# The decode attention's loop begins on the first half's queries; the experts' weights are requested behind the sixth gathers

## The diff under test

ScalarE makes all eight copies of the first half's queries, and TensorE enters the loop with these. The second half's queries are turned into other banks (6 and 7), and their eight copies are made inside the steps 0 to 3 of the loop, one by VectorE and one by ScalarE in each; TensorE waits for them at step 4. The buffers of the two halves' queries are laid apart so that a half's copies fall on its own. The request for the experts' weights also waits for the sixth group of gathers.

```diff
--- before.py
+++ after.py
@@ -1386,9 +1386,10 @@
         raw_k = cut(wmid, 5120, 1024).rearrange("p (g k f) -> p g k f", g=NT, k=GRP)
         sqr_k = cut(wmid, 1024, 1024).rearrange("p (g k f) -> p g k f", g=NT, k=GRP)
         qtok = cut(wmid, 3072, 2048).rearrange("p (g f) -> p g f", g=NT)
-        raw_q = cut(work, 0, 2048).rearrange("p (g k f) -> p g k f", g=NT, k=8)
-        sqr_q = cut(work, 2048, 2048).rearrange("p (g k f) -> p g k f", g=NT, k=8)
-        turns_q = cut(work, 4096, 2048).rearrange("p (m g k f) -> p m g k f", m=4, g=4, k=8)
+        raw_q, sqr_q = (work[:, 0:8192].rearrange("p (n x) -> p n x", n=2)[:, :, i * 1024:(i + 1) * 1024]
+                        .rearrange("p n (g k f) -> p n g k f", g=4, k=8) for i in range(2))
+        turns_q = work[:, 0:8192].rearrange("p (n x) -> p n x", n=2)[:, :, 2048:4096] \
+            .rearrange("p n (m g k f) -> p n m g k f", m=4, g=4, k=8)
         turns_k = cut(work, 6144, 1024).rearrange("p (m g k f) -> p m g k f", m=4, g=4, k=GRP)
         tables = cut(wmid, 0, 1024).rearrange("p (u m g f) -> p u m g f", u=2, m=4, g=NT)
         pT = cut(wmid, 0, 1024).rearrange("p (b a q) -> p b a q", b=4, a=2)
@@ -1413,6 +1414,7 @@
 
         KIND = dict(q=(0, 8, raw_q, sqr_q, turns_q), k=(1, GRP, raw_k, sqr_k, turns_k))
         KV_AT, Q_AT = 0, 4
+        QT_BANK = ((0, 2), (6, 7))
 
         def half_of(name, n):
             u, heads, raw, sqr, turns = KIND[name]
@@ -1423,6 +1425,8 @@
                 o = qtok[:, g, :].rearrange("p g (k f) -> p g k f", k=8)
             else:
                 o = newkv[:, g, 0:P].rearrange("p g (k f) -> p g k f", k=GRP)
+            if name == "q":
+                return heads, raw[:, n], sqr[:, n], turns[:, n], ms, o, tables[:, u, :, g, :]
             return heads, raw[:, g], sqr[:, g], turns, ms, o, tables[:, u, :, g, :]
 
         def make_tables(dve):
@@ -1495,10 +1499,10 @@
                 pe.wait_ge(sem("page_v_raw"), 2)
                 for hh in range(2):
                     for g in range(4 * n, 4 * n + 4):
-                        tr = nc.tensor.transpose(ps[:, 2 * hh + n, (g % 4) * P:(g % 4 + 1) * P],
+                        tr = nc.tensor.transpose(ps[:, QT_BANK[n][hh], (g % 4) * P:(g % 4 + 1) * P],
                                                  qtok[:, g, hh * P:(hh + 1) * P], ident)
                     tr.then_inc(sem("page_qt"), 1)
-            pe.wait_ge(sem("page_qm"), 16)
+            pe.wait_ge(sem("page_qm"), 8)
             pe.wait_ge(sem("page_table"), 10 + B // 4)
             pe.wait_ge(sem("page_token"), 2)
 
@@ -1580,6 +1584,8 @@
                     turn(b - 1)
                 if b % 4 == 1 and b // 4 + 1 < B // 4:
                     keys(b // 4 + 1)
+                if b == 4:
+                    pe.wait_ge(sem("page_qm"), 16)
                 if b >= 4 and b % 4 == 0:
                     turn_last(b // 4 - 1)
                 if b == B:
@@ -1596,12 +1602,11 @@
             for name in ("k", "q"):
                 for n in range(2):
                     rotate(dve, name, n)
-            for n in range(2):
-                dve.wait_ge(sem("page_qt"), 2 * n + 1)
-                for g in range(GRP):
-                    nc.vector.tensor_scalar(qmask[:, 16 * n:16 * n + 16, g, 0, :],
-                                            ps[:, n, :].rearrange("p (b t) -> p b t", t=S),
-                                            const("quad16")[:, g:g + 1], None, ALU.mult).then_inc(sem("page_qm"), 1)
+
+            def late_queries(g):
+                dve.wait_ge(sem("page_qt"), 3)
+                nc.vector.tensor_scalar(qmask[:, 16:32, g, 0, :], ps[:, QT_BANK[1][0], :].rearrange("p (b t) -> p b t", t=S),
+                                        const("quad16")[:, g:g + 1], None, ALU.mult).then_inc(sem("page_qm"), 1)
 
             def before(b):
                 dve.wait_ge(sem("page_scores"), b + 1)
@@ -1634,6 +1639,8 @@
                     after(b - 1)
                 if b >= 2:
                     keep(b - 2)
+                if b < GRP:
+                    late_queries(b)
                 for _ in range(0 if b < 17 or b >= B else 2 if b < 21 else 1 if b == 27 else 3):
                     next(first, None)
 
@@ -1670,14 +1677,19 @@
             act.wait_ge(sem("fold_done"), 2)
             nc.scalar.activation(page_wo[:, :, D:D + NE], ps[:, 5, 0:KC * NE].rearrange("p (k e) -> p k e", k=KC), ACT.Copy)\
                 .then_inc(sem("fold_kept"), 1)
+
+            def queries(n, hh, g):
+                act.wait_ge(sem("page_qt"), 2 * n + hh + 1)
+                nc.scalar.activation(qmask[:, 16 * n:16 * n + 16, g, hh, :],
+                                     ps[:, QT_BANK[n][hh], :].rearrange("p (b t) -> p b t", t=S), ACT.Copy,
+                                     scale=const("quad16")[:, g:g + 1]).then_inc(sem("page_qm"), 1)
+
+            act.wait_ge(sem("page_rot"), 3)
+            for g in range(GRP):
+                queries(0, 0, g)
             root("q", 1)
-            act.wait_ge(sem("page_rot"), 4)
-            for n in range(2):
-                act.wait_ge(sem("page_qt"), 2 * n + 2)
-                for g in range(GRP):
-                    nc.scalar.activation(qmask[:, 16 * n:16 * n + 16, g, 1, :],
-                                         ps[:, 2 + n, :].rearrange("p (b t) -> p b t", t=S), ACT.Copy,
-                                         scale=const("quad16")[:, g:g + 1]).then_inc(sem("page_qm"), 1)
+            for g in range(GRP):
+                queries(0, 1, g)
 
             def keep_last(q4):
                 act.wait_ge(sem("page_lturned"), q4 + 1)
@@ -1722,6 +1734,8 @@
                     nc.scalar.activation(pex[:, b % 3, a, :], ps[:, 2 + b % 2, a * NKEY:(a + 1) * NKEY], ACT.Exp,
                                          bias=pst[:, b, a:a + 1], accum_out=pst[:, b, 2 + a:3 + a])\
                         .then_inc(sem("page_exp"), 1)
+                if b < GRP:
+                    queries(1, 1, b)
                 if b % 4 == 0 and b:
                     keep_last(b // 4 - 1)
                 if b == 20:
@@ -2282,6 +2296,7 @@
                              newkv[:, 4 * n:4 * n + 4, :]).then_inc(sem("page_new"), 16)
             sp.wait_ge(sem("lin_scaled"), 16)
             sp.wait_ge(sem("lin_mem"), 4)
+            sp.wait_ge(sem("overlay1"), 16 * 10)
             by_expert = wE_d.rearrange("(e p) f -> p e f", p=P)
             sp.dma_start(w_high, by_expert[:, LOW:NE + 1, :]).then_inc(sem("ld_wE"), 16)
             sp.dma_start(w_low, by_expert[:, 0:LOW, :]).then_inc(sem("ld_wE_low"), 16)
```

## The program it belongs to

```python
def _L1_cond2_ref(x, Wq, Wk, Wv, Wo, q_norm_scale, k_norm_scale, k_blocks, v_blocks, block_tables, kv_lens):
    ...
    q = _rms(q, q_norm_scale)
    k = _rms(k, k_norm_scale)
    pos = kv_lens[:, None] + jnp.arange(Tx, dtype=jnp.int32)
    q = _rope(q, pos)
    k = _rope(k, pos)
    ...
    k_blocks = k_blocks.at[blk, :, off, :].set(k.transpose(0, 2, 1, 3))
    v_blocks = v_blocks.at[blk, :, off, :].set(v.transpose(0, 2, 1, 3))
    ...
    scores = jnp.einsum('bghtd,bgsd->bghts', qg, k_all) * SCALE
    allowed = (kpos[None, None, :] <= pos[:, :, None]) & (kpos[None, None, :] > pos[:, :, None] - WINDOW)
    scores = jnp.where(allowed[:, None, None, :, :], scores, -jnp.inf)
    p = jax.nn.softmax(scores, axis=-1)
    o = jnp.einsum('bghts,bgsd->bghtd', p, v_all).reshape(Bx, H, Tx, HD)
```

## The kernel as it stood

| what | value |
|---|---|
| median of 3 runs | 540.41 us (539.81 to 545.87) |
| profiled execution, its own time | 541.05 us |
| its span in the trace | 538.9 us |
| mean granted TensorE clock, share of full speed | 0.947 |
| busy share of the span: TensorE, VectorE, ScalarE, GpSimd | 87%, 67%, 49%, 47% |

### One profiled run, no edit

The page is one execution under the profiler, slowest core; times in us unless marked ns, Lnnn a source line. Parts: engine busy times, 40 slices in busy tenths (PEclk is TensorE's granted clock), DMA queues, the critical chain, the costliest instruction groups (busy, mean ns, idle before and its releaser), DMA issues. The chain is left out here.

```text
span 538.9 us, 10845 instructions
## 1 busy us (share of the span) xinstructions
PE 467.2 (87%) x4161; PEld 359.7 (67%) x4161; DVE 362.6 (67%) x805; ACT 261.5 (49%) x583; POOL 255.2 (47%) x233
## 2 busy tenths in 40 slices
PE   2888879999899899999998788984899889799963
PEld 0576547888688778887776444573787766599952
DVE  2647657888668768886478755398688977734423
ACT  7257764343344243432467643163777763334530
POOL 5026543464355357876666300017777027336650
PEclk9799999999999999999999899895799989989995
DMA  4554737000000002222200000049211002498516
GB/s 161 207 199 186 298 143 234 0 1 1 1 0 1 1 29 69 58 60 68 91 2 3 1 1 1 1 155 393 95 28 32 5 1 99 142 320 282 159 60 234
DMA packets 23650, 51.51 MB, mean 96 GB/s; under 512 B 4216, under 2 KB 14609, under 8 KB 22448
## 3 DMA queue, kind: packets, MB, share of 16 engines
q1 hardware_dynamic: 17632, 40.62, 21.8%
q0 software_dynamic: 5968, 10.22, 6.1%
HBM read 43.99 MB, written 12.37 MB: 105 GB/s over the span
## 5 line engine op out<-in xcount | busy, mean ns | idle before, releaser
L756 PE MATMUL ps<-x_split,gate_up_split 128*128 128x512 f32 x384 | 96.4, 393 | 0.1
L756 PEld LDWEIGHTS ps<-x_split,gate_up_split 128*128 128x128 f32 x384 | 72.0, 188 | 17.2 <-issue 1.5
L2230 POOL DMA_INDIRECT wbig<-new_kv,prepi x40 | 43.8, 1096 | 66.0 <-DMA new_kv<-work 54.1
L950 POOL TENSOR_TENSOR gate_up_split<-wbig,gate_up_split 128x768 fp32r<-128x768 f32 (+1 forms) x24 | 41.5, 1731 | 52.4 <-ACT gate_up_split L888 52.3
L869 DVE TENSOR_TENSOR hidden_split<-work,hidden_split 128x512 fp32r<-128x512 f32 x34 | 37.6, 1105 | 21.7 <-ACT hidden_split L939 21.7
L939 ACT ACTIVATE hidden_split<-work 128x512 fp32r<-128x512 f32 x34 | 21.4, 630 | 49.8 <-DVE work L863 49.8
L778 PE MATMUL ps<-hidden_split,down_split 128*128 128x512 f32 x160 | 42.5, 395 | 2.6 <-issue 1.4
L2161 POOL DMA_INDIRECT chosen<-work,wbig x31 | 30.5, 984 | 28.5 <-issue 15.0
L956 POOL TENSOR_TENSOR down_split<-wbig,down_split 128x384 fp32r<-128x384 f32 (+1 forms) x24 | 29.1, 1213 | 25.9 <-ACT down_split L895 25.8
L2230 POOL DMA_INDIRECT wbig<-in_cache_dram,prepi x32 | 33.5, 1047 | 7.6 <-issue 7.1
L778 PEld LDWEIGHTS ps<-hidden_split,down_split 128*128 128x128 f32 x160 | 29.8, 188 | 10.6 <-issue 4.2
(11 more groups left out here) (358 smaller groups left out, 1159.1 us busy)
## 6 DMA issues: line engine op xcount, KB each, us to landing
work<-in_wE_dram SPq DMA_DIRECT2D x1, 5376.0 KB, 19.5
wbig<-in_wF_dram SPq DMA_DIRECT2D x3, 1664.0 KB, 6.8
sorted<-wmid SPq DMA_DIRECT2D x1, 3999.0 KB, 15.5
wbig<-in_wG_dram SPq DMA_DIRECT2D x1, 3072.0 KB, 10.6
wbig<-in_wE_dram SPq DMA_DIRECT2D x6, 384.0 KB
wbig<-chosen SPq DMA_DIRECT2D x4, 512.0 KB, 5.5
wbig<-sorted SPq DMA_DIRECT2D x1, 1935.0 KB, 13.8
wmid<-in_wE_dram SPq DMA_DIRECT2D x5, 384.0 KB
```

What stands on the lines that cost most here:

```text
L756: mm = nc.tensor.matmul(o, self.gus[:, w % 2, a, 2 * m + k, :], self.xs[:, b, k, n * HALF:(n + 1) * HALF], start=(k == 0 and a == b), stop ...
L950: nc.gpsimd.tensor_tensor(self.gus[:, k % 2, 1, 0:self.gu_chunks], self.gate_up[:, :, j * P:(j + 1) * P], self.gus[:, k % 2, 0, 0:self.gu_ ...
L2230: return nc.gpsimd.indirect_dma_start(dst, None, table, bass.IndirectOffsetOnAxis(ap=rows.bitcast(U32), axis=0), **({} if bound is None el ...
```

## Forecast, written ahead of the run

The prediction took the chain of waits around the change to run through VectorE, whose eight masks delay the first keys. It summed 540.4 - 3.3 + 1.5 = 538.6 us, range 536.3 to 541.0.

## On the chip

New time over old: 0.9951, so close to no change.

The changed kernel takes 539.25 us (median of 20 runs, 535.49 to 545.26), the kernel before 542.87 us (20 runs, 539.48 to 546.09; its first three gave 540.41). The ratio is 0.9951, 95% interval 0.9929 to 0.9974: 2.7 us less (1.4 to 3.9). Each ratio here is an estimate of its own over the comparable (fast) runs, so it can differ from the quotient of the two medians, which lie 3.6 us apart here. The profiled execution took 538.74 us by its own time, with a span of 536.5 us and a mean granted TensorE clock of 0.962 (before 0.947).

The account below looks back on a forecast made before the run.

Parts of the forecast that it names:

- The entry, 3.3 us earlier: Loop entry: with VectorE's eight masks off the path, the loop begins at about 372.6 us instead of 375.86, removing 3.3 us.
- The late masks, 1.5 us given back: Loop steps 0 to 3: gaps hold the masks in 0 and 1; 2 x 0.66 plus 0.2 us for ScalarE are given back.
- The weights at about 403 us, still early: Experts' weights: request moves from 358 to about 403 us, landing near 423 us, still before ScalarE's first split behind the loop.
- The gathers of the last two groups have several us in hand: Late loop: the last two groups' gathers share the queues with the weights, but have several us to spare.
- The rest of the program only shifted: Rest of the program: merely shifted in time, with no term of its own in the sum to 538.6 us.
- The opposite case, all of it on the chain: Steps 0 to 3: all masks lie on the chain, 4 x (0.66 + 0.59) = 5.0 us against 3.3, giving 542.1 us.

## Review

### Why the time fell, and where the prediction's steps held

The change made the kernel 2.7 us faster (ratio 0.9951, 0.9929 to 0.9974); 1.8 us were forecast. The main cause that the traces show is the earlier entry into the loop: the first keys are turned 3.5 us earlier, the loop gives back 2.1 us of that, and 1.4 us are left at its end. Another 1.2 us of the profiled pair is TensorE's clock behind the loop, which is not shown to come from the change. Neither part of the change alone gave anything measurable: the changed loop with the weights requested as early as before has a ratio of 1.0005 (0.9971 to 1.0039), the later request on the old loop 1.0017 (0.9984 to 1.0050).

The timed runs alone do not show how the gain divides, because time goes with the mean granted clock in both kernels. Six of the changed kernel's 20 runs had a mean clock of 0.947 to 0.951 and a median of 542.9 us, six had 0.953 to 0.957 and 539.9 us. Of 52 runs of the kernel before, taken with the experiments, 28 at the lower clocks have a median of 542.85 us and 12 at the higher ones 540.5 us. At like clocks the two kernels hardly differ; the changed one ran at the higher clocks more often (median 0.956 against 0.948). Part of that may be the change's own doing, as the half clock around the loop's entry lasted 17.1 us in its profile and 20.5 us before, which is 0.003 of the mean. How much of the rest is chance stays open.

*The entry, 3.3 us earlier.* Held. The prediction put the first keys at 372.6 us, behind the second half's turning instead of behind VectorE's eight masks; they came at 372.19 us. Counted from the start of that turning it is 1.76 us instead of 5.27, so 3.5 us. What the prediction did not see is the condition. It gave the gathers of the first group no term, though they were issued amid 6.5 MB of weights. With the early request left in place the first keys waited 1.59 us for a gather that took 5.73 us to land, and half of the gain at the entry was lost. The later request is what makes the gathers ready for an earlier loop. Up to the loop's end the early request cost only 0.4 us, though (68.93 us from the turning against 68.51), since the seventh keys then had no gather to wait for.

*The late masks, 1.5 us given back.* The second half's eight copies move into the loop's steps 0 to 3, one on VectorE and one on ScalarE in each. The mechanism held, the size was off: the stretch from the first to the third keys grew by 0.95 us (13.22 to 14.17), and leaving the late copies out brought it to 13.28 us, so they cost 0.9 us. TensorE had half its clock for 7.1 to 7.5 us of the stretch in all three, so the difference is not the clock's. VectorE's gaps and ScalarE's hid more of the 4 x (0.74 + 0.69) = 5.7 us of work than was counted. The opposite case, all of it on the chain, is refuted by the same number.

*The weights at about 403 us, still early.* Held: requested at 405.4 us, landed at about 424.4 us, used at 438.2 us.

*The gathers of the last two groups have several us in hand.* This step failed. The prediction moved the weights behind the sixth group and took the spare time of the seventh as enough, without pricing a gather in their traffic. It said that they share the queues; the profile lists the gathers under one queue (q0) and the load under another (q1), which alone took 91% of the 16 DMA engines' time from 405.4 to 424 us. The seventh group's last gather took 6.27 us, the loop waited 0.99 us for it, and the sixth to the seventh keys took 8.72 us instead of 7.57. With the request behind the seventh group the wait was gone and the stretch was 7.57 us again.

*The rest of the program only shifted.* This failed too. Behind the loop, from GpSimd's first subtraction of the experts' weights to its last row sent, the kernel before took 23.36 us and the changed one 22.20 us. In the profile before, TensorE's granted clock fell to half (1.2 GHz) at about 441.2 us and stayed there to about 444.7 us; after the change it stayed at 2.4 GHz. Over eight profiled executions the stretch is 22.2 to 22.4 us where the clock stayed full and 23.3 to 23.4 us where it fell. With TensorE's idle time in the last steps of the old kernel filled by products that nobody reads, the clock stayed full and the stretch took 22.33 us. So the 1.16 us are the clock's. Why it fell in one execution and not in another stays open, and nothing ties it to the change: counted from the turning of the eighth keys, TensorE was busy for 3.49 to 3.50 of the 5 us ahead of this stretch in all six profiles without filled idle time, and the clock fell in both of the old loop and in one of the four of the changed loop, the one without the late masks.

So the loop itself gave 1.4 us (3.5 - 0.95 - 1.15 - 0.06, the last between the seventh and the eighth keys), against 1.8 us forecast, and the clock behind it 1.2 us in the profiled pair. That the predicted 538.6 us lies near the measured 539.25 us is luck twice over: in the profiled pair the missed wait for the gather and the clock's gain nearly cancel, and the sum started from 540.4 us, the median of three runs, where twenty gave 542.87 us.

### What to carry to other kernels

Before a consumer is moved earlier, ask whether its other inputs will be there: here the first keys' gathers, hidden behind VectorE's masks, became the next limit at once, and half of the earlier entry was lost until the bulk load beside them was moved as well. A bulk load that is moved takes its price along, so look up what small transfers lie in its new place and how long one takes beside it (here about 6 us instead of 2.5). Work put into the gaps of an alternating loop costs less than its sum, 0.9 us of 5.7 here, and leaving it out may only bring the loop to the next wait sooner.

### What the runs showed of the hardware

A request that waits for a gather went out 2.5 to 2.7 us after that gather's issue in four profiles where only gathers were under way (4.2 us in a fifth, unexplained). Amid the 5.4 MB load a gather took 5.73 to 6.27 us to land (two chains, two kernels). The Trainium skill (DMA: Bandwidth & Descriptors, section "Queues, rings and completion order") states that each DMA engine takes turns between the queues it has work for, a packet at a time. The traces agree as far as they go: the gather landed amid the load rather than behind it, since the load ran on to about 424.4 us and the gather was there at 416.3.

TensorE's granted clock fell behind the loop in three of eight profiles, one of them of the changed loop, at a cost of about 1.1 us each time, although TensorE's busy time in the 5 us ahead was the same to 0.01 us in all six profiles without filled idle time. The Trainium skill (TensorE: Matmul & The Clock Gate, section "Part 1: The HAM clock gate (the "warmup" mystery)") states that the throttled clock is the default and activity releases it; that filling the idle time kept the granted clock at 1.00 from 436 to 450 us agrees with it.

The same kernel spread more than the change is worth: 20 runs of the changed kernel lay between 535.49 and 545.26 us, at mean granted clocks of 0.947 to 0.962. That is why the small steps here are read from stretches of the trace, counted from a common event, and not from the times.
